# Reordering the first loads of a transformer layer: activations first, in two pieces, and the first weights behind them on one queue

## The chip, the cores and the metric

The kernel runs on all 8 NeuronCores of one Trainium2 chip. Each core computes one of 8 independent sequences with the same program and the same weights; the cores exchange nothing. The metric is device microseconds of the slowest core, as a median of runs. The profile shows one execution; a core's span is the time from its first to its last instruction.

## The reference

For each core, x has 1024 tokens of 256 numbers, all in f32. What is computed, cut to its core:

```python
# per sequence: S = 1024 tokens, D = 256, 16 heads of 16
y = layernorm(x) @ W1 + b1                  # 256 -> 768: per head q, k, v
w = softmax(causal(q @ k.T / 4))            # per head
x = x + layernorm((w @ v) @ W2 + b2)
xn = layernorm(x)
s = sigmoid(xn @ gate_w.T)                  # 16 experts, the best 8 of s + expert_bias are kept
y = sum over 16 experts of combine * down(silu(gate(xn)) * up(xn))  +  one shared expert
x = x + layernorm(y)
```

## The kernel before

**Stages.** The 1024 tokens are two tiles of 512 (`NT` = 2), and a tile is four blocks of 128 (`SUB` = 4). The tile `x` holds both in SBUF for the whole run. The kernel first takes the layer norm of both tiles, transposes them on TensorE, and forms q and k of the first group of 4 heads; then comes attention (`ATTENTION`, an order made at build time by a small scheduler), then the experts (`EXPERTS`). Matrix products are made exact to f32 by splitting each operand in a high and a low part (`w1_hi`, `w1_lo`, `xT_hi`, `xT_lo`) and adding three products.

**Engines and order.** Each engine has one stream of instructions, written by hand in its own block (`block.sync` for SP, which issues most DMAs, `block.gpsimd` for POOL, `block.vector` for DVE, `block.scalar` for ACT, `block.tensor` for PE). An engine runs its stream strictly in order; a wait on a semaphore holds back everything behind it. The change does not touch the order that the scheduler made.

**The start, engine by engine.** The first loads are issued with no wait: on SP's queue the first tile of x (L496, 512 KB), the identity that the transposes need (L497), the second tile of x (L498), the placing matrices (L499) and the expert bias (L500); on ACT's queue W1 (L903, 768 KB into `w_stage`), the bias of q and k (L904) and the bias of v (L905, 128 KB, into a part of `probs` that is unused until attention). Then, for the first tile:

- DVE: `x_moments(0)` (L675) waits for the tile and takes the statistics of its four blocks (L295, L301); then the low part of W1 (L680, which waits for the high part); then `x_moments(1)`; then `split_x(0)`, the low part of the transposed first tile (L686); then three small casts (L714).
- POOL: `root(0)` (L306 to L312) turns the moments into scale and shift; `root(1)` the same for the second tile; then 18 memsets (L610), in order, that fill the stacked key and query tiles.
- ACT: the high part of W1 (L939, waits for W1), then the normalized first tile (L317), then the high part of the transposed tile (L914), then the placing matrices (L943), then the second tile's normalization.
- PE: transposes of the first tile (L1026), two q/k products of 12 matmuls each in all (L274), transposes of the second tile, its two products, 24 placing matmuls (L1054), then attention.

When the products of the other heads are stored in DRAM and the row maxima of the first group are known, SP loads the key and query stacks of the other groups (`load_stacks(2, NG)`: the waits at L519 and the one behind it on the 18 fills, the DMAs at L530 and L527). The next score matmuls of PE wait for that load.

**Names in the rows.** `norm_x_*` belongs to the first layer norm, `normed` is the normalized tile, `banks` is PSUM, `k_stack` and `q_stack` are the stacked keys and queries, `qk_scratch` is their copy in DRAM.

Of the kernel before, what the change touches and what calls it, by code (L numbers as in the profile page):

```python
# [17 lines left out]
P = 128  # L18
EPS = 1e-5
S, D, H, DH = 1024, 256, 16, 16  # L20
TILE = 512
NT = S // TILE
# [305 lines left out]
def build(nc, x_in, w1_in, b1c_in, b1v_in, w2_in, gate_in, ebias_in, w_in, ident_in, masks_in,  # L328
# [4 lines left out]
    with ExitStack() as es:  # L333
        def sb(name, shape, dt=F32):
            return es.enter_context(nc.sbuf_tensor(name, shape, dt))

        def sem(name):
            return es.enter_context(nc.semaphore(name))


        x = sb("x", [P, NT, SUB, D])
# [7 lines left out]
        w1s = stage[:, 0].rearrange("p (c n) -> p c n", c=KC)  # L349
# [33 lines left out]
        bv = pt[:, PROBS - 1, 0, 0:D]  # L383
# [49 lines left out]

            return ps[:, step.bank].rearrange("p (h n) -> p h n", h=len(par))[:, :, c0:c1]

        s_x = [sem(f"x_loaded{t}") for t in range(NT)]
        s_id, s_w1, s_b1, s_mask, s_eb = (sem(n) for n in (
            "ident_loaded", "w1_loaded", "b1_loaded", "masks_loaded", "expert_bias_loaded"))
        norms = [Norm(sb, sem, n, exponent) for n in ("norm_x", "norm_z", "norm_x1", "norm_y")]
        n_x, n_z, n_x1, n_y = norms  # L440
# [23 lines left out]
        def uses(n):  # L464

            return [m for m in range(n) if ORDER[m][1] == ORDER[n][1]]

        last_use = {w: max(n for n, (w_, _) in enumerate(ORDER) if w_ == w) for w in range(NW)}
        LOADS = 3 * 2 * (NT + 1) * 16
        FILLS = 6  # L470
# [21 lines left out]
        with nc.Block() as block:  # L492

            @block.sync
            def _(sp):
                sp.dma_start(x[:, 0], x_in[0:TILE, :].rearrange("(s p) d -> p s d", p=P)).then_inc(s_x[0], 16)  # L496
                sp.dma_start(ident[:], ident_in).then_inc(s_id, 16)  # L497
                sp.dma_start(x[:, 1], x_in[TILE:2 * TILE, :].rearrange("(s p) d -> p s d", p=P)).then_inc(s_x[1], 16)  # L498
                sp.dma_start(place_stage, place_in.rearrange("p a m -> p (a m)")).then_inc(s_place, 16)  # L499
                sp.dma_start(eb[:], ebias_in).then_inc(s_eb, 16)  # L500
                sp.wait_ge(s_w1l, 1)
                sp.dma_start(masks_stage, masks_in).then_inc(s_mask, 16)
# [83 lines left out]
                for half in range(2 * NT):  # L586
                    t, subs = half // 2, slice(half % 2 * SUB // 2, (half % 2 + 1) * SUB // 2)
# [84 lines left out]
            def _(dve):  # L672

                def x_moments(t):
                    dve.wait_ge(s_x[t], 16)  # L675
                    n_x.moments(dve, t, lambda s: x[:, t, s])

                x_moments(0)
                dve.wait_ge(s_w1h, 1)
                dve.tensor_tensor(w1[1], w1s, w1[0].bitcast(F32), ALU.subtract).then_inc(s_w1l, 1)  # L680
                x_moments(1)

                def split_x(t):
# [46 lines left out]
                    last.then_inc(s_vc, 1)  # L730

                dve.wait_ge(s_vones, 1)

                def z_moments(t, z):
                    n_z.moments(dve, t, lambda s: z[:, s], lambda s: dve.wait_ge(s_z, SUB * t + with_bank(s)))
# [17 lines left out]
                def split(w, a):  # L753

                    dve.wait_ge(s_es[w % STAGES], 16 * (w // STAGES + 1))
                    freed = max(n for n, (g, _) in enumerate(HALVES) if g * HG <= 3 * w + 2)
                    dve.wait_ge(s_pv, key_count(freed + 1))
                    dve.tensor_copy(wh[:, w, a], es_[w % STAGES][:, a]).then_inc(s_eh, 1)
                    dve.wait_ge(s_eh, 3 * w + a + 1)
                    dve.tensor_tensor(wl[:, w, a], es_[w % STAGES][:, a], wh[:, w, a].bitcast(F32), ALU.subtract  # L760
                                      ).then_inc(s_el, 1)
# [123 lines left out]
                for step in EXPERTS:  # L885
# [9 lines left out]
                    if step.kind == "finish":  # L895
                        t, = step.args
# [3 lines left out]

            @block.scalar
            def _(act):
                act.dma_start(w1s, w1_in).then_inc(s_w1, 16)  # L903
                act.dma_start(bc[:], b1c_in).then_inc(s_b1, 16)  # L904
                act.dma_start(bv, b1v_in).then_inc(s_b1, 16)  # L905

                def normed(t):
                    after(act, s_xT, KC * t)
                    n_x.apply(act, t, lambda s: x[:, t, s], lambda s: xn[:, s])
# [6 lines left out]
                def round_qk(n, src):  # L916
                    t, c = QK_ORDER[n]
                    act.wait_ge(s_q, n + 1)
                    if n == QK_FIRST:
                        act.wait_ge(s_qkst, STORED[0])  # L920
                        act.wait_ge(s_pl, NT * PLACES)
                    act.activation(qk[0][:, c // 2, t * TILE:(t + 1) * TILE], src, ACT.Identity,
                                   bias=bc[:, c:c + 1]).then_inc(s_qh, 1)
# [18 lines left out]
                act.wait_ge(s_place, 16)  # L942
                act.activation(place_flat, place_stage, ACT.Copy).then_inc(s_placer, 1)  # L943
                normed(1)
                act.wait_ge(s_b1, 32)
                round_qk(0, ps[:, 2])
                round_qk(1, ps[:, 3])
                round_x(1)
# [51 lines left out]
                for step in EXPERTS:  # L1000
# [11 lines left out]
                    if step.kind == "finish":  # L1012
                        t, = step.args
# [4 lines left out]
            def _(pe):  # L1018
# [25 lines left out]
                def place_stacks(t):  # L1044

                    rows = slice(0, HG * DH)
                    pe.wait_ge(s_ql, 2 * t + 2)
                    for i, (which, _) in enumerate(places()):
                        m = t * PLACES + i
                        before = m - len(PLACE_BANKS)  # L1050
                        if before >= 0:
                            pe.wait_ge(s_pd if before % 2 else s_pa, before // 2 + 1)
                        for part in range(2):
                            last = pe.matmul(ps[:, PLACE_BANKS[m % len(PLACE_BANKS)]], place[:, 2 * i + part],  # L1054
                                             qk[part][rows, which, t * TILE:(t + 1) * TILE], start=part == 0,
                                             stop=part == 1)
                        last.then_inc(s_pl, 1)
# [72 lines left out]
                for step in ATTENTION:  # L1130
# [45 lines left out]
                    if step.kind == "maxima":  # L1176
                        n, = step.args
                        if HALVES[n][1]:
                            pe.wait_ge(s_merged, sum(qh for _, qh in HALVES[:n + 1]))
                        else:  # L1180
                            pe.wait_ge(s_mx, first_count(n))
                        pe.transpose(ps[0:2 * PAIRS * SUB, step.bank, 0:P], mx[:, n % 2, 0], ident[:]).then_inc(s_mT, 1)
# [97 lines left out]
```

## Time and profile before

| | value |
|---|---|
| median of 3 runs | 547.19 us (547.01 to 547.76) |
| profiled execution, its own time | 547.12 us |
| its slowest core's span | 544.2 us (core 4) |
| spans of the 8 cores | 541.2 to 544.2 us |
| busy, core 4 | PE 492.4 us (90%), DVE 356.8, ACT 201.4, POOL 176.1 |

The profiled execution took 547.12 us and its longest span is 544.2 us, so 2.9 us lie around the span. PE is busy for 90% of the span; the rest of its time is mostly at the start, before its first instruction, and around 80 us, where it waits for the stacks. How to read the rows further down: a row of the timeline begins with the start in us from the span's first instruction and the duration; `x4` behind a row means four instructions merged into one row; what ended an engine's idle time stands in square brackets.

### The profile page before, as it was taken

Reading aid. Unit: us, or ns where it says so; the run is one execution under the profiler, and the core shown is the slowest. Engines: PE = TensorE matmul, PEld = TensorE weight load, DVE = VectorE, ACT = ScalarE, POOL = GpSimd, SP = SyncE. Lnnn points to the kernel's source line nnn. Section 1 sums busy time; section 2 is a strip of 40 time slices with the busy share of each in tenths; the row PEclk is TensorE's granted clock in tenths of the full one; section 3 lists DMA queues with packets and bytes.
Section 4 is the critical chain, followed back from the end, with each engine's and each line's share of the span. In section 5 each row is a group of like instructions: output and inputs, shape, how many; then the busy total and the mean of one; then the engine's idle time right before and its main releaser. Section 6 shows DMA issues by size and latency. Waiting matters only on the chain.

```text
span 544.2 us, 7804 instructions; the slowest of 8 cores (541.2 to 544.2 us)
## 1 busy us (share of the span) xinstructions
PE 492.4 (90%) x2940; PEld 391.2 (72%) x2940; DVE 356.8 (66%) x714; ACT 201.4 (37%) x365; POOL 176.1 (32%) x199
## 2 busy tenths in 40 slices
PE   0579984999899989999999999999999999999992
PEld 0459664476676745469878888888888888888881
DVE  1557982458986594445949766656667566676666
ACT  2542131655456367832413232322323223222233
POOL 1997000112211150221304883245532355310002
PEclk9989996999999999999999999999999999999997
DMA  7038893300200010300000311111011110000002
GB/s 178 10 88 168 193 125 46 120 3 4 61 4 3 2 59 4 118 2 1 2 0 2 116 59 59 58 59 59 4 56 59 59 59 0 1 2 0 1 0 77
DMA packets 13916, 26.13 MB, mean 48 GB/s; under 512 B 5388, under 2 KB 8088, under 8 KB 13880
## 3 DMA queue, kind: packets, MB, share of 16 engines
q1 hardware_dynamic: 13192, 24.65, 17.9%
q10 hardware_dynamic: 432, 0.92, 0.7%
q0 software_dynamic: 256, 0.08, 0.4%
q8 instruction: 23, 0.38, 0.3%
q14 instruction: 13, 0.11, 0.1%
HBM read 21.14 MB, written 4.19 MB: 47 GB/s over the span
## 4 chain that ended last, share of the span: by engine, by line
PE 78%; DVE 8%; DMA 6%; ACT 3%; issue 2%; SPq 2%; POOL 1%; ACTq 0%; POOLq 0%
PE banks L274 56%; PE banks L1076 12%; PE banks L1173 6%; DMA k_stack<-qk_scratch 4%; PE banks L1078 2%; DVE max L853 2%; DMA x<-in_x 2%; ACT probs L985 1%; PE banks L1054 1%; SPq L530 1%; PE banks L1026 1%; DVE probs L799 1%; ACT normed L317 1%; DVE norm_x_stats L744 0%; SPq L564 0%
## 5 line engine op out<-in xcount | busy, mean ns | idle before, releaser
L274 PE MATMUL banks<-xT_hi,k_stack 128*128 128x512 f32 x544 | 176.6, 396 | 1.1 <-issue 0.8
L274 PEld LDWEIGHTS banks<-xT_hi,k_stack 128*128 128x128 f32 x544 | 102.3, 188 | 24.7 <-issue 1.7
L853 DVE TENSOR_REDUCE max<-banks 128x1 f32<-128x512 f32 (+3 forms) x160 | 93.6, 626 | 40.2 <-PE banks L1078 29.9
L985 ACT ACTIVATE probs<-banks 128x512 f32<-128x512 f32 (+2 forms) x160 | 82.3, 559 | 85.8 <-PE banks L1078 70.7
L274 PE MATMUL banks<-xT_lo,k_stack 128*128 128x512 f32 x272 | 107.5, 395 | 0.0
L274 PEld LDWEIGHTS banks<-k_stack 128*128 128x128 f32 x816 | 101.9, 190 | 4.3 <-DVE k_stack L783 0.9
L274 PE MATMUL banks<-k_stack 128*128 128x256 f32 x816 | 103.2, 282 | 0.8 <-DVE k_stack L783 0.7
L1007 ACT ACTIVATE probs<-banks 128x512 f32<-128x512 f32 x68 | 40.5, 598 | 162.4 <-PE banks L274 162.3
L777 DVE SCALAR_TENSOR_TENSOR probs<-probs,banks 128x512 f32<-128x512 f32 x68 | 46.7, 687 | 81.8 <-ACT probs L1007 81.7
L643 POOL TENSOR_TENSOR k_stack<-w_stage,one 128x512 fp32r<-128x512 f32 x39 | 44.7, 1146 | 114.1 <-PE banks L274 114.1
L1076 PE MATMUL banks<-k_stack,q_stack 128*128 128x512 f32 (+2 forms) x192 | 68.0, 399 | 11.1 <-DMA k_stack<-qk_scratch 9.0
L1076 PE MATMUL banks<-q_stack,k_stack 128*128 128x512 f32 (+2 forms) x192 | 68.9, 404 | 1.8 <-DVE max L853 1.3
L274 PEld LDWEIGHTS banks<-xT_lo,k_stack 128*128 128x128 f32 x272 | 51.2, 188 | 10.9
L1011 ACT ACTIVATE k_stack<-probs 128x512 fp32r<-128x512 f32 x68 | 42.7, 628 | 35.7 <-DVE probs L779 35.7
L1076 PEld LDWEIGHTS banks<-q_stack,k_stack 128*128 128x128 f32 x192 | 35.8, 192 | 26.8 <-DVE max L853 9.7
L1076 PEld LDWEIGHTS banks<-k_stack,q_stack 128*128 128x128 f32 x192 | 36.2, 192 | 25.9 <-issue 14.1
L799 DVE SCALAR_TENSOR_TENSOR probs<-banks,combine,probs 128x256 f32<-128x256 f32 x128 | 53.0, 475 | 2.4 <-PE banks L274 2.4
L647 POOL TENSOR_TENSOR k_stack<-w_stage,k_stack 128x512 fp32r<-128x512 f32 x39 | 50.7, 1300 | 3.0
L783 DVE TENSOR_TENSOR k_stack<-probs,k_stack 128x512 fp32r<-128x512 f32 x68 | 48.9, 722 | 3.0
L779 DVE SCALAR_TENSOR_TENSOR probs<-probs,banks 128x512 f32<-128x512 f32 x68 | 46.7, 687 | 2.3
L1173 PE MATMUL banks<-probs,v 128*32 128x512 f32 (+3 forms) x384 | 41.0, 500 | 2.8 <-ACT probs L985 2.0
L630 POOL DMA_DIRECT2D sums<-attn_raw x8 | 5.9, 741 | 79.3 <-ACT attn_raw L999 79.3
(117 smaller groups left out, 456.8 us busy)
## 6 DMA issues: line engine op xcount, KB each, us to landing
w_stage<-in_w SPq DMA_DIRECT2D x17, 768.0 KB, 4.4
q_stack<-qk_scratch SPq DMA_DIRECT2D x12, 128.0 KB, 6.9
k_stack<-qk_scratch SPq DMA_DIRECT2D x6, 256.0 KB, 17.1
x<-in_x SPq DMA_DIRECT2D x2, 512.0 KB, 11.1
qk_scratch<-qk_hi SPq DMA_DIRECT2D x4, 256.0 KB, 6.3
qk_scratch<-qk_lo SPq DMA_DIRECT2D x4, 256.0 KB, 6.4
out<-x SPq DMA_DIRECT2D x4, 256.0 KB, 2.3
w_stage<-in_w ACTq DMA_DIRECT2D x1, 768.0 KB, 8.2
```

Source lines behind the costliest of these rows:

```text
L274: last = pe.matmul(out, a(c), b(c), start=(c == 0 and n == 0), stop=(c == chunks - 1 and n == 2))
L643: pool.tensor_tensor(wh[:, r, a].rearrange("p c n -> p (c n)"), es_[w % STAGES][:, a].rearrange("p c n -> p (c n)"), one[:].broadcast_to(( ...
L647: pool.tensor_tensor(wl[:, r, a], es_[w % STAGES][:, a], wh[:, r, a].bitcast(F32), ALU.subtract).then_inc(s_el, 1)
L777: dve.scalar_tensor_tensor(v[:, k], th[:, k], 1.0, ps_g[:, k], ALU.add, ALU.mult).then_inc(s_g, 1)
L779: dve.scalar_tensor_tensor(h[:, r, k], v[:, k], 0.5, ps_u[:, k], ALU.mult, ALU.mult).then_inc(s_h, 1)
L783: dve.tensor_tensor(hl[:, r, k], h[:, r, k], hh[:, r, k].bitcast(F32), ALU.subtract).then_inc(s_hl, 1)
L799: dve.scalar_tensor_tensor(y[:, t, s], ps_y(t)[:, s], combine[:, t, s, w - 1:w], y[:, t, s], ALU.mult, ALU.add).then_inc(s_acc, 1)
L853: dve.tensor_reduce(m[:, par[0]:par[-1] + 1, pr, i % SUB], heads(step, par, 0, seen(n, i, part)), AX.X, ALU.max).then_inc(s_mx, 1)
L985: act.activation(pt[:, key % PROBS, 2 * pr + par[0]:2 * pr + par[-1] + 1, 0:w], heads(step, par, wide - w, wide), ACT.Exp, scale=float(DH) ...
L1011: act.activation(hh[:, n % 2, k], h[:, n % 2, k], ACT.Copy).then_inc(s_hh, 1)
L1076: last = pe.matmul(o, lhs(par), rhs(par), start=True, stop=mask_at is None)
L1173: last = pe.matmul(po[hd * SLOT:(hd + 1) * SLOT, TILE - w:TILE], vs[:, j, col:col + SLOT], pt[:, key % PROBS, hd, 0:w], start=j == 0, stop ...
```

## The change

It splits the load of the first tile of x into two DMAs of two blocks (256 KB) each, with a semaphore for each half, moves the load of W1 from ACT's queue to SP's, directly behind these two and ahead of the identity, and moves the bias of v from ACT's queue to SP's, behind the placing matrices and with a semaphore of its own. DVE waits for each half of the first tile ahead of the blocks that lie in it, and for the bias of v at the end of its start-up code.

```diff
-        s_x = [sem(f"x_loaded{t}") for t in range(NT)]
+        s_x = [sem(f"x_loaded{t}") for t in ("0a", "0b", "1")]
+        s_bv = sem("b1_of_v_loaded")
...
             def _(sp):
-                sp.dma_start(x[:, 0], x_in[0:TILE, :].rearrange("(s p) d -> p s d", p=P)).then_inc(s_x[0], 16)
+                for q in range(2):
+                    sp.dma_start(x[:, 0, 2 * q:2 * q + 2], x_in[2 * q * P:2 * (q + 1) * P, :].rearrange(
+                        "(s p) d -> p s d", p=P)).then_inc(s_x[q], 16)
+                sp.dma_start(w1s, w1_in).then_inc(s_w1, 16)
                 sp.dma_start(ident[:], ident_in).then_inc(s_id, 16)
-                sp.dma_start(x[:, 1], x_in[TILE:2 * TILE, :].rearrange("(s p) d -> p s d", p=P)).then_inc(s_x[1], 16)
+                sp.dma_start(x[:, 1], x_in[TILE:2 * TILE, :].rearrange("(s p) d -> p s d", p=P)).then_inc(s_x[2], 16)
                 sp.dma_start(place_stage, place_in.rearrange("p a m -> p (a m)")).then_inc(s_place, 16)
+                sp.dma_start(bv, b1v_in).then_inc(s_bv, 16)
                 sp.dma_start(eb[:], ebias_in).then_inc(s_eb, 16)
...
                 def x_moments(t):
-                    dve.wait_ge(s_x[t], 16)
-                    n_x.moments(dve, t, lambda s: x[:, t, s])
+                    n_x.moments(dve, t, lambda s: x[:, t, s], lambda s: dve.wait_ge(s_x[2 if t else s // 2], 16))
...
                 dve.wait_ge(s_vones, 1)
+                dve.wait_ge(s_bv, 16)
...
             def _(act):
-                act.dma_start(w1s, w1_in).then_inc(s_w1, 16)
                 act.dma_start(bc[:], b1c_in).then_inc(s_b1, 16)
-                act.dma_start(bv, b1v_in).then_inc(s_b1, 16)
...
-                act.wait_ge(s_b1, 32)
+                act.wait_ge(s_b1, 16)
```

SP's stream at the start of the program, before (`in_w` is W1 here, `in_place` the placing matrices, `in_b1v` the bias of v):

```order
L496 DMA x<-in_x 128x4x256
L497 DMA ident<-in_ident 128x128
L498 DMA x<-in_x 128x4x256
L499 DMA w_stage<-in_place 64x1536
L500 DMA bias_expert<-in_ebias 128x16
L502 DMA w_stage<-in_masks 128x128
```

And SP's stream now:

```order
L498 DMA x<-in_x 128x2x256 x2
L500 DMA w_stage<-in_w 128x1536
L501 DMA ident<-in_ident 128x128
L502 DMA x<-in_x 128x4x256
L503 DMA w_stage<-in_place 64x1536
L504 DMA probs<-in_b1v 128x256
L505 DMA bias_expert<-in_ebias 128x16
L507 DMA w_stage<-in_masks 128x128
```

The identity, the second tile of x and all that follows now stand behind W1 on the same queue, and the first tile of x is two DMAs.

ACT's stream at its start, before:

```order
L903 DMA w_stage<-in_w 128x1536
L904 DMA bias_qk<-in_b1c 128x6
L905 DMA probs<-in_b1v 128x256
L939 ACT_TABLE_LOAD
L939 ACTIVATE w_hi<-w_stage 128x1536
L317 ACTIVATE normed<-x,norm_x_shift,norm_x_rstd 128x256 x4
```

And now:

```order
L908 DMA bias_qk<-in_b1c 128x6
L942 ACT_TABLE_LOAD
L942 ACTIVATE w_hi<-w_stage 128x1536
L317 ACTIVATE normed<-x,norm_x_shift,norm_x_rstd 128x256 x4
L917 ACTIVATE xT_hi<-banks 128x512 x2
```

Two of ACT's three loads are gone; the high part of W1 still stands ahead of the normalization of x.

## Rows read from the trace of the kernel before

**Rows 1.** Spans of three cores, with the mean granted TensorE clock.

```profile
core 0: 541.6 us, clock 0.982
...
core 4: 544.2 us, clock 0.982
...
core 7: 543.9 us, clock 0.978
```

**Rows 2.** Chain that ended last, core 4: start us, duration us, what.

```profile
0.73 10.39 DMA x<-in_x
...
16.43 0.61 ACT normed L317
...
19.92 0.52 DVE xT_lo L686
...
21.35 5.12 PE banks L274 x12
...
60.63 0.02 SPq L519
...
68.59 19.97 DMA k_stack<-qk_scratch
...
88.70 0.55 PE banks L1076
```

**Rows 3.** Timeline of core 4, start of the program.

```profile
2.25 1.43 SPq L499 DMA_DIRECT2D w_stage<-in_place  x1
...
8.97 1.48 ACT L939 ACTIVATE w_hi<-w_stage 128x1536 fp32r<-128x1536 f32 x1 [5.54 <-DMA w_stage<-in_w]
...
12.88 1.73 DVE L680 TENSOR_TENSOR w_lo<-w_stage,w_hi 128x1536 fp32r<-128x1536 f32 x1
...
14.52 1.40 DVE L295 BATCH_NORM_STATS2 norm_x_stats<-x 128x6 f32<-128x256 f32 x4
...
15.96 0.38 DVE L301 BATCH_NORM_AGGREGATE norm_x_meanvar<-norm_x_stats 128x2 f32<-128x6 f32 x4
...
50.21 1.81 POOL L610 MEMSET q_stack<- 32x2048 f32 x1
```

**Rows 4.** Stretches of core 4: busy time of each engine, last two DMA share and GB/s.

```profile
0.00:5.00 5.00, 0.00 (x0) 0.00 (x0) 0.00 (x0) 1.28 (x1) 2.27 (x7) 1.00 0.53 116
0.00:8.00 8.00, 0.00 (x0) 0.00 (x0) 0.00 (x0) 1.28 (x1) 2.27 (x7) 1.00 0.66 150
0.00:10.00 10.00, 0.00 (x0) 0.00 (x0) 0.00 (x0) 2.31 (x2) 2.27 (x7) 1.00 0.74 189
...
9.00:10.00 1.00, 0.00 (x0) 0.00 (x0) 0.00 (x0) 1.00 (x1) 0.00 (x0) 1.00 1.10 362
```

**Rows 5.** First 5 us of core 4 by DMA queue: packets, MB, share (q1 SP's, q10 ACT's).

```profile
q10 hardware_dynamic: 84, 0.52, 41.5%
q1 hardware_dynamic: 60, 0.06, 11.7%
```

**Rows 6.** Loads by tile, core 4: issuing queue, count, KB, median us to landing.

```profile
w_stage<-in_w SPq DMA_DIRECT2D x17, 768.0 KB, 4.4
...
w_stage<-in_place SPq DMA_DIRECT2D x1, 384.0 KB, 12.2
```

**Rows 7.** The loads of the two tiles of x, core 4: us from issue to landing.

```profile
DMA to landing us min/median/max: 10.4/11.1/11.7
```

**Rows 8.** Timeline of core 7, DVE: second tile's statistics and the low part.

```profile
13.22 1.41 DVE L295 BATCH_NORM_STATS2 norm_x_stats<-x 128x6 f32<-128x256 f32 x4 [0.43 <-DMA x<-in_x]
...
18.09 1.29 DVE L686 TENSOR_TENSOR xT_lo<-banks,xT_hi 128x512 fp32r<-128x512 f32 x2 [3.05 <-ACT xT_hi L914]
```

**Rows 9.** Timeline of core 0, DVE: the low part of the first tile.

```profile
17.92 1.29 DVE L686 TENSOR_TENSOR xT_lo<-banks,xT_hi 128x512 fp32r<-128x512 f32 x2 [3.59 <-ACT xT_hi L914]
```

**Rows 10.** Stretches of core 7 as in group 4; third number from the end: granted clock.

```profile
30.00:32.00 2.00, 2.00 (x6) 1.54 (x5) 0.73 (x1) 0.69 (x1) 1.92 (x2) 0.50 0.00 0
38.00:42.00 4.00, 3.06 (x11) 2.38 (x10) 1.52 (x3) 0.69 (x1) 3.82 (x3) 0.63 0.59 132
```

## The prediction

> **What bounds the kernel now.** I read the cores first, then the chain of waits, then the start of the timeline, and last the DMA traffic of the first 10 us. PE is busy for 90% of the span, so only two things can be worth time here: work taken off PE, or a start that comes earlier. The change takes nothing off PE; the question is the start.
>
> The chain that ended last begins with a wait of 10.39 us for the first tile of x [rows 2]. It has no slack from there on: the moments (DVE, POOL), `normed` on ACT from 16.43, the transposes, the low part `xT_lo` on DVE from 19.92, the first q/k product of PE from 21.35, and so on to the release of the stack load at 60.63 (SP, L519) and its landing at 88.56, after which PE goes on at 88.70 [rows 2]. The reader is to see that every link is an event, none a fixed time, so an earlier x moves them all.
>
> Whether a shift at the start reaches the end can be read off the cores, because x lands on them at different times. Take the start of the first `xT_lo` as the mark, M. Core 0 has M = 17.92 and a span of 541.6, core 4 19.92 and 544.2, core 7 18.09 and 543.9 [rows 1 to 3, 8, 9]. Span minus M is 523.7, 524.3 and 525.8: two cores that differ by 2.0 us in M differ by 2.6 in the span. Core 7 is the odd one: in two stretches, 30 to 32 and 38 to 42 us, its TensorE was granted 0.50 and 0.63 of its 2.4 GHz [rows 10], and it has the lowest mean clock [rows 1]. So a core's span is M plus 524 to 526, and the change is worth what it does to M on the slowest core.
>
> Why x is late: both tiles of x stand on SP's queue, W1 on ACT's, and both queues feed the same DMA engines. In the first 5 us ACT's queue moved 0.52 MB in 84 packets, SP's 0.06 MB in 60 [rows 5]. That is 6 KB a packet for W1 and 1 KB for x, so W1 gets nearly all the bytes: it is there at 8.97, while x comes at 11.12 [rows 2, 3]. Before ACT can use x it must have W1, and DVE, POOL and ACT then need 16.43 - 11.12 = 5.3 us more; W1's work (1.48 us on ACT) hides in this.
>
> **The change, part by part.** M is set by the latest of four gates. X is the landing of x's second half, W that of W1, V that of the second tile of x.
>
> - POOL's gate, from x. Landing to `normed` is now 5.3 us; with halves only two of the four statistics (1.40 us in all [rows 3]) come behind the last landing, so 4.6; `normed` to M is 19.92 - 16.43 = 3.5. M = X + 8.1.
> - ACT's gate, from W1: `w_hi` 1.48, which stands ahead of `normed` in ACT's order, then the same 3.5. M = W + 5.0.
> - DVE's gate, from W1: `w_lo` stands behind `w_hi` and ahead of the second tile's statistics and of `xT_lo`. 1.48 + 1.64 (12.88 to 14.52) + 1.82 (14.52 to the end of 15.96 + 0.38) [rows 3]. M = W + 5.0 as well.
> - The second tile's gate: M = V + 1.8, if V is later than W + 3.1. Now V costs nothing on core 4, but 0.43 us of waiting on core 7 [rows 8].
>
> So the wait changes its place: W1 was early and hidden behind x, now x is early and W1 is what ACT and DVE wait for.
>
> The landings are not in the trace and I bound them by bytes. x's first tile is 0.52 MB, with W1 1.31 MB, and with the identity and the second tile 1.90 MB. On core 4, 0.58 MB had moved by 5 us, 1.20 by 8 and 1.89 by 10 (116, 150 and 189 GB/s times the stretch) [rows 4]. The mean engine would thus be through x at about 4.7, through W1 at 8.3 and through the second tile at 10.0, and these are lower bounds as long as the total rate stays. The slowest of the DMA engines lags: the first tile landed at 11.12 and the second at about 13.5 (an issue some 0.5 us ahead of the one at 2.25 plus the 11.7 of the longer one) [rows 3, 7], both some 3 us after the mean. Since x and W1 together were in at 11.12, with the identity and other loads competing, 11.1 is the upper bound of W, and 13.5 that of V, which now has fewer bytes beside it (v's bias is behind it). I take the middle for W, 9.7, and for V 12.6, nearer to what it does now; X is bounded by 4.7 and by W less W1's share, I take 5.2.
>
> M on core 4: POOL 13.3, W1 14.7, second tile 14.4. So **M = 14.7 instead of 19.92, 5.2 us earlier**. Core 7 is 1.8 us earlier now, and its statistics waited for the second tile until 13.2 [rows 8]; with W 9.7 less some 1 us and V 0.8 us under the 13.2, M is 14.2 instead of 18.09, 3.9 earlier.
>
> One limit is worth a comparison. The stretch from 9 to 10 us moved 362 GB/s, but the 8 us from the start only 150 on the mean [rows 4]. The Trainium skill, "DMA: Bandwidth & Descriptors", Specifications, gives about 358 GB/s of HBM for a core while its neighbour also streams; by it the bytes of x and W1 take 3.7 us, an estimate, and the time would be that of the first rival, 540 to 541. The trace agrees in the stretch from 9 us and disagrees before (why, no row tells), and I go by the measured stretch.
>
> What costs nothing, and its cover. Two issues ahead of W1 on SP: the fourth issue begins at 2.25 now and the first at 0.73 [rows 2, 3], 0.5 us each, so W1's begins near 1.75, and its turn on the engines comes at 4.7. One issue held SP for 1.43 us [rows 3]; even two such holds end before the second tile's turn at 8.3. The placing matrices landed at 2.25 + 12.2 = 14.5 [rows 3, 6], and are needed by ACT behind `xT_hi`, which with M = 14.7 ends at about 15.2; if they came 2 us late, PE would still be busy with its first products. The identity stands behind W1 but is needed only behind `w_hi` and the first block of `normed`, 1.48 + 0.61 = 2.1 us after W. The masks are issued after `w_lo`, which ends 1.7 us earlier (W + 3.2 instead of 14.6), and their casts follow M. v's bias is needed only in attention, behind PE's placing matmuls. Of the 18 fills of POOL the last ended at 50.21 + 1.81 = 52.0 and the load waits until 60.6 [rows 2, 3]: 8.6 us of slack. They start after the second tile's moments, which at V + 1.8 move only 2 us; then they end near 50, ahead of L519 at about 55.4.
>
> Sum: core 4 ends at 14.7 + 524.3 = 539.0. Core 7 with its present clock ends at 14.2 + 525.8 = 540.0. Which core gets a second low stretch I can't foresee; that one of eight does is likely, so I take 539.9 for the slowest, and with the 2.9 us around the span **542.8 us**, against 547.12 of the profiled execution, which lies within 0.1 us of the median 547.19. That is 4.3 us or 0.8% faster.
>
> **Rivals.**
>
> - *The loads run at full rate from the start* (another size, same side). A load of 768 KB that has SP's queue to itself lands 4.4 us after its issue [rows 6], of which 2.2 are its bytes at 362 GB/s, and 2.2 the rest. So X is 0.73 + 1.45 + 2.2 = 4.4 and W 0.73 + 3.6 + 2.2 = 6.5, and POOL's gate is the last: M = 12.5, span 536.8 to 538.3, time 540 to 541. For it: nothing competes with x any more, and core 4's last stretch. Against it: the DMA engines moved 150 GB/s at a busy share of 0.66 in the first 8 us, and 362 at 1.10 later [rows 4], so a busy engine was a third slower at the start.
> - *The shift is lost before the end.* If the stack load were released by something that does not move, the time would stay at 547.2. The fills are the candidate, with 8.6 us of slack. Against it: cores 0 and 4 carry a 2 us difference to the end.
> - *One queue makes the second tile late* (slower). DVE takes the second tile's statistics ahead of `xT_lo`, in order, so M = V + 1.8. V stands behind x, W1 and the identity now, and nothing can overtake. It decides against the change when V passes 18.1, and by more than 0.2% (1.1 us) at 19.2; at V = 20.2 the time is 549.3. That needs the queue to move 1.90 MB at 110 GB/s or less. Against it: 189 GB/s over the first 10 us.
> - *W1 late, but not that late*: W beyond 11.1 or V beyond 14.3, M 16.1 or more, time 544.8 to 546.
>
> **How the numbers follow.** The forecast 0.77; full rate 0.10; W1 later 0.07; the shift lost 0.03; second tile late 0.03. The forecast's own ends: W = 8.3 and no core with a second low stretch, 13.3 + 524.3 + 2.9 = 540.5; W = 11.1 with one, 16.1 + 525.8 + 2.9 = 544.8. It holds nearly 8 in 10 alone; with a little of the first rival the range is 540.3 to 544.8. A change under 0.2% (1.1 us) can't be told from none. Faster 0.94 (forecast, full rate, later W1), same 0.03, slower 0.03.
>
> **What would show it.** The chain should begin with W1 or the second tile of x, no longer with the first; the first statistics should start in two pairs, near 5 us; ACT's `w_hi` should wait for W1 until 8.3 to 11.1 and `normed` follow at once, where now it waits for POOL; the first `xT_lo` should start at 13.3 to 16.1 on every core, and span minus that start stay at 523.7 to 526. The forecast is wrong if DVE idles before the second tile's statistics for more than 3 us, if span minus M grows beyond 526 (then a later stage took the shift back), or if more cores show two stretches of low clock.

## The result, and the profile after

The changed kernel takes 543.03 us (median of four runs, 542.63 to 544.32) against 547.10 of the kernel before on the same chip. The ratio is 0.9924, with a 95% interval from 0.9903 to 0.9945: 4.1 us less, where 4.3 were forecast. In some runs one die shows a lower granted clock and a longer span: ratios leave such runs out, and for e5 to e9 below, where every run is of this kind, the kernel before included, the time given is that of the slowest of the other die's four cores ("on the four cores"), which for the kernel before is 545.0 us (544.2 beside e9).

Pages and spans first. The profiled execution took 542.63 us; its slowest core is core 1 now, and 1.8 us lie around its span, where it was 2.9.

```profile
span 540.8 us, 7805 instructions; the slowest of 8 cores (538.3 to 540.8 us)
...
PE 493.1 (91%) x2940; PEld 391.5 (72%) x2940; DVE 354.4 (66%) x714; ACT 202.0 (37%) x365; POOL 174.9 (32%) x199
```

PE's busy time is what it was; the span lost time in which PE was idle. Spans and granted clock of four cores, to be put beside [rows 1]:

```profile
core 0: 539.5 us, clock 0.981
core 1: 540.8 us, clock 0.982
...
core 4: 539.7 us, clock 0.982
...
core 7: 538.8 us, clock 0.982
```

The chain of core 1, which ended last (start, duration, what; answers to [rows 2]):

```profile
2.71 11.49 DMA x<-in_x
14.22 1.42 DVE norm_x_stats L295 x4
...
17.36 5.41 PE banks L274 x12
...
65.06 19.54 DMA k_stack<-qk_scratch
```

It begins with the second tile of x, not with the first. The first product of PE starts at 17.36 (21.35 before), and the stack load at 65.06 (68.59 before). The shift at the start is 4.0 us, and 3.5 of them are still there 50 us later.

The start of core 1 in the timeline (answers to [rows 3]):

```profile
3.73 0.75 DVE L295 BATCH_NORM_STATS2 norm_x_stats<-x 128x6 f32<-128x256 f32 x2 [3.73 <-DMA x<-in_x]
4.65 0.75 DVE L295 BATCH_NORM_STATS2 norm_x_stats<-x 128x6 f32<-128x256 f32 x2 [0.17 <-DMA x<-in_x]
6.01 0.24 POOL L306 TENSOR_SCALAR norm_x_shift<-norm_x_meanvar 128x4 f32<-128x4 f32 x1 [3.21 <-DVE norm_x_meanvar L301]
7.75 0.20 POOL L312 TENSOR_TENSOR norm_x_shift<-norm_x_neg_mean,norm_x_rstd 128x4 f32<-128x4 f32 x1
10.06 1.48 ACT L942 ACTIVATE w_hi<-w_stage 128x1536 fp32r<-128x1536 f32 x1 [7.59 <-DMA w_stage<-in_w]
11.45 2.07 ACT L317 ACTIVATE normed<-x,norm_x_shift,norm_x_rstd 128x256 f32<-128x256 f32 x4
11.58 1.76 DVE L684 TENSOR_TENSOR w_lo<-w_stage,w_hi 128x1536 fp32r<-128x1536 f32 x1 [5.76 <-ACT w_hi L942]
14.22 1.41 DVE L295 BATCH_NORM_STATS2 norm_x_stats<-x 128x6 f32<-128x256 f32 x4 [0.89 <-DMA x<-in_x]
15.96 1.26 DVE L690 TENSOR_TENSOR xT_lo<-banks,xT_hi 128x512 fp32r<-128x512 f32 x2
```

The two halves of x are used from 3.73 and 4.65; scale and shift are ready at 7.95, 3.5 us ahead of `normed`, which follows `w_hi` with no wait behind it. ACT waited 7.59 us for W1: the wait has moved from x to W1. DVE then idles 0.89 us for the second tile, and on this core that is the last gate. On core 4, W1 is the last one, and the first `xT_lo` starts at 14.65 where it was 19.92:

```profile
9.60 1.48 ACT L942 ACTIVATE w_hi<-w_stage 128x1536 fp32r<-128x1536 f32 x1 [7.12 <-DMA w_stage<-in_w]
...
12.91 1.41 DVE L295 BATCH_NORM_STATS2 norm_x_stats<-x 128x6 f32<-128x256 f32 x4
...
14.65 1.25 DVE L690 TENSOR_TENSOR xT_lo<-banks,xT_hi 128x512 fp32r<-128x512 f32 x2
```

The gates of the prediction on every core, read in the same way (W and V as the starts of `w_hi` and of the second tile's statistics; W + 5.0 and V + 1.8 as it has them; us):

| core | W | V | W + 5.0 | V + 1.8 | M | span | span - M | M before |
|---|---|---|---|---|---|---|---|---|
| 0 | 10.23 | 13.42 | 15.2 | 15.2 | 15.15 | 539.5 | 524.4 | 17.92 |
| 1 | 10.06 | 14.22 | 15.1 | 16.0 | 15.96 | 540.8 | 524.8 | 18.55 |
| 2 | 9.50 | 13.18 | 14.5 | 15.0 | 14.92 | 538.7 | 523.8 | 18.59 |
| 3 | 8.92 | 12.20 | 13.9 | 14.0 | 13.94 | 539.6 | 525.7 | 17.98 |
| 4 | 9.60 | 12.91 | 14.6 | 14.7 | 14.65 | 539.7 | 525.1 | 19.92 |
| 5 | 9.55 | 12.75 | 14.6 | 14.6 | 14.47 | 538.3 | 523.8 | 17.60 |
| 6 | 9.98 | 13.17 | 15.0 | 15.0 | 14.90 | 540.1 | 525.2 | 17.37 |
| 7 | 10.12 | 13.31 | 15.1 | 15.1 | 15.04 | 538.8 | 523.8 | 18.09 |

M is 2.5 to 5.3 us earlier on the eight cores, most on core 4, which was the slowest. V + 1.8 is above W + 5.0 by 0.4 us or more only on cores 1 and 2; elsewhere the statistics stand where they do because `w_lo` has just ended.

The DMA rate at the start (core 4; busy time of each engine, last two DMA share and GB/s; answers to [rows 4]):

```profile
0.00:5.00 5.00, 0.00 (x0) 0.00 (x0) 1.19 (x4) 1.28 (x1) 2.27 (x7) 1.00 0.54 123
0.00:8.00 8.00, 0.00 (x0) 0.00 (x0) 1.88 (x8) 1.28 (x1) 3.97 (x11) 1.00 0.63 161
0.00:10.00 10.00, 0.00 (x0) 0.00 (x0) 1.88 (x8) 1.68 (x2) 3.97 (x11) 1.00 0.69 187
```

It is 123, 161 and 187 GB/s, and was 116, 150 and 189: the loads are in another order, at the same rate.

### The profile page after: what moved, and what is told of

Read it like the earlier page. It is cut to its first block, busy times and chain, and to the rows that moved or that the text cites. A ratio compares the mean times of both kernels' runs of the same rounds, so it can differ in the third digit from the quotient of the medians.

```text
span 540.8 us, 7805 instructions; the slowest of 8 cores (538.3 to 540.8 us)
## 1 busy us (share of the span) xinstructions
PE 493.1 (91%) x2940; PEld 391.5 (72%) x2940; DVE 354.4 (66%) x714; ACT 202.0 (37%) x365; POOL 174.9 (32%) x199
## 4 chain that ended last, share of the span: by engine, by line
PE 78%; DVE 8%; DMA 6%; ACT 2%; SPq 2%; issue 2%; POOL 1%; ACTq 0%; POOLq 0%
PE banks L274 56%; PE banks L1079 11%; PE banks L1176 6%; DMA k_stack<-qk_scratch 4%; DMA x<-in_x 2%; PE banks L1081 2%; DVE max L858 2%; ACT probs L988 1%; PE banks L1057 1%; SPq L535 1%; DVE probs L804 1%; DMA inverse_by_head<-inverse_parts 1%; DVE norm_x_stats L749 0%; SPq L569 0%; DVE norm_y_stats L295 0%
```

## The experiments

Each experiment starts from the changed kernel, and M is again the start of the first `xT_lo`. The first four (e1 to e4) ran on one chip (the kernel before: 547.27 us there). The next five (e5 to e9) ran on another one, on which the change itself was not measured, so they are read by M and by the waits, and by their time only against the kernel before.

**Is the split the gain?** The first tile in one DMA, all else as in the change.

```diff
-                for q in range(2):
-                    sp.dma_start(x[:, 0, 2 * q:2 * q + 2], ...).then_inc(s_x[q], 16)
+                sp.dma_start(x[:, 0], ...).then_inc(s_x[0], 16)
...
-                    n_x.moments(dve, t, ..., lambda s: dve.wait_ge(s_x[2 if t else s // 2], 16))
+                    n_x.moments(dve, t, ..., lambda s: dve.wait_ge(s_x[2 if t else 0], 16))
```

> The change, but with the first tile of x again in one DMA (order and queues as in the change). Theory A (W1 and the second tile of x are the last gates, the first tile has over 1 us of slack): 543.0 us, within 0.6 of the change; the first statistics start about 1 us later, the first xT_lo where it was (14 to 16). Theory B (the split is what helped): 545 or more.

Measured: 542.96 us, ratio 0.9931 [0.9908, 0.9954], M 13.3 to 16.4. Not told apart from the change: the split is not the gain. The first statistics start at 4.8 to 8.1 us, where the change has 3.7 to 4.5; I had expected about 1 us later, and on some cores it is over 3. The split has a small use that I had not seen. On core 1 of this run POOL's last step falls beside DVE's `w_lo`:

```profile
10.73 1.76 DVE L682 TENSOR_TENSOR w_lo<-w_stage,w_hi 128x1536 fp32r<-128x1536 f32 x1 [1.76 <-ACT w_hi L940]
...
10.91 1.64 POOL L312 TENSOR_TENSOR norm_x_shift<-norm_x_neg_mean,norm_x_rstd 128x4 f32<-128x4 f32 x1
...
12.58 2.07 ACT L317 ACTIVATE normed<-x,norm_x_shift,norm_x_rstd 128x256 f32<-128x256 f32 x4 [1.88 <-POOL norm_x_shift L312]
```

The step takes 1.64 us instead of 0.20, and `normed` waits for it. In the change POOL is done before `w_lo` starts on every core.

**The split alone.** W1 and the bias of v back on ACT's queue.

```diff
-                sp.dma_start(w1s, w1_in).then_inc(s_w1, 16)
...
-                sp.dma_start(bv, b1v_in).then_inc(s_bv, 16)
...
             def _(act):
+                act.dma_start(w1s, w1_in).then_inc(s_w1, 16)
                 act.dma_start(bc[:], b1c_in).then_inc(s_b1, 16)
+                act.dma_start(bv, b1v_in).then_inc(s_bv, 16)
```

> The split alone: the first tile in two DMAs on SP, W1 and both biases on ACT's queue as before. Theory A: x still starves behind W1's large packets, the second half lands near 9 to 11 us, time 546.5 to 547.3. Theory B (the split is what helped): 543 to 545.

Measured: 546.73 us, ratio 0.9994 [0.9977, 1.0011], M 16.8 to 18.4. No change that can be measured. Core 4:

```profile
7.39 1.48 ACT L942 ACTIVATE w_hi<-w_stage 128x1536 fp32r<-128x1536 f32 x1 [3.96 <-DMA w_stage<-in_w]
...
9.49 0.75 DVE L295 BATCH_NORM_STATS2 norm_x_stats<-x 128x6 f32<-128x256 f32 x2 [1.01 <-DMA x<-in_x]
...
17.61 1.29 DVE L688 TENSOR_TENSOR xT_lo<-banks,xT_hi 128x512 fp32r<-128x512 f32 x2 [2.77 <-ACT xT_hi L917]
```

W1 is early, the second half of x comes at 9.49, as late as one DMA did on most cores before. So x is early only when W1 does not compete with it from the start. The bias of v moved too; e4 shows that it is not the reason.

**One queue, W1 ahead of x.**

```diff
             def _(sp):
+                sp.dma_start(w1s, w1_in).then_inc(s_w1, 16)
                 for q in range(2):
...
-                sp.dma_start(w1s, w1_in).then_inc(s_w1, 16)
```

> The change with one swap: W1 ahead of the two halves of x, all on SP's queue. Theory A (order decides): W1 is there near 7 us, the second half of x where W1 was (9 to 10.2), and the moments and POOL's steps then come behind it: first xT_lo at 16 to 18, 2 us later than in the change, time 544.5 to 546.5. Theory C (it is one queue instead of two that helped, not the order): 543.0, as the change.

Measured: 545.67 us, ratio 0.9967 [0.9951, 0.9982], M 15.9 to 18.3: by the ratio 1.8 us of the gain, not 4. Core 4:

```profile
6.61 1.48 ACT L942 ACTIVATE w_hi<-w_stage 128x1536 fp32r<-128x1536 f32 x1 [4.15 <-DMA w_stage<-in_w]
...
8.46 0.75 DVE L295 BATCH_NORM_STATS2 norm_x_stats<-x 128x6 f32<-128x256 f32 x2 [0.53 <-DMA x<-in_x]
...
9.83 1.54 POOL L306 TENSOR_SCALAR norm_x_shift<-norm_x_meanvar 128x4 f32<-128x4 f32 x1 [7.03 <-DVE norm_x_meanvar L301]
...
16.59 1.29 DVE L690 TENSOR_TENSOR xT_lo<-banks,xT_hi 128x512 fp32r<-128x512 f32 x2 [3.58 <-ACT xT_hi L917]
```

The order on the queue matters: behind the landing of x's second half stand 8.1 us of work here (8.46 to 16.59), behind that of W1 only 5.0, so x must be the first.

**The bias of v beside, on ACT's queue.**

```diff
-                sp.dma_start(bv, b1v_in).then_inc(s_bv, 16)
...
                 act.dma_start(bc[:], b1c_in).then_inc(s_b1, 16)
+                act.dma_start(bv, b1v_in).then_inc(s_bv, 16)
```

> The change with the bias of v back on ACT's queue at the start, so 128 KB compete with x. Theory A: the bytes ahead of W1 grow by a tenth, W1 and the second tile land about 0.3 to 0.6 us later: 543.2 to 543.8. Rival (the place of this bias is nothing): 543.0.

Measured: 543.51 us, ratio 0.9935 [0.9911, 0.9958]; not told apart from the change. The second half of x came at 5.05 to 7.4 instead of 5.9 at the latest (6.59 on core 4), but it had slack up to W1, which came at 8.8 to 11.0. So the bias's place at the end is worth nothing that can be measured.

**More bytes ahead of W1.** The placing matrices (384 KB) between x and W1; run as e5, and again as f3 on a third chip, with the change itself beside it (f1).

```diff
+                sp.dma_start(place_stage, ...).then_inc(s_place, 16)
                 sp.dma_start(w1s, w1_in).then_inc(s_w1, 16)
...
-                sp.dma_start(place_stage, ...).then_inc(s_place, 16)
```

> A dose: the change with the placing matrices (384 KB) moved ahead of W1 on SP's queue. Theory A (W1 and the second tile, counted in bytes, set the start): at the 0.17 to 0.19 MB a us of the first 10 us both land about 2.0 us later, M goes to 16 to 18, time 544.6 to 545.6. Rival (W1 has slack behind the moments): 543.0, as the change.

> The dose again, for the same reason: placing matrices ahead of W1. Theory A: M rises by 1 to 2 us over the change (16.0 to 16.5 in the earlier run against 13.9 to 16.0), time 0.5 to 2 us over the change. Rival: within 0.4 of the change.

> The change itself once more, so that the next two are compared with it on one chip. 542.5 to 543.6, 0.7 to 0.9% under the kernel before.

Measured: e5 541.8 us on the four cores, 3.2 under the kernel before, `w_hi` at 11.1 to 11.2. On the third chip (kernel before 546.94): the change 543.15, ratio 0.9924 [0.9903, 0.9945]; with the matrices ahead 545.04, ratio 0.9960 [0.9944, 0.9975], M 15.7 to 16.9. Core 4 of the latter:

```profile
11.09 1.48 ACT L942 ACTIVATE w_hi<-w_stage 128x1536 fp32r<-128x1536 f32 x1 [8.62 <-DMA w_stage<-in_w]
...
16.00 1.26 DVE L690 TENSOR_TENSOR xT_lo<-banks,xT_hi 128x512 fp32r<-128x512 f32 x2
```

x is as early as in the change, W1 is later by 2 us (9.03 on core 4 of the change beside it), and about half the gain is gone: what now decides is the landing of W1, and it comes later with more bytes ahead of it.

**Fewer bytes in what is waited for.** Only the third of W1 that the first q and k need is loaded behind x (the columns of W1 laid out so that q and k of the first group lie together); the rest follows behind the placing matrices, and its high and low parts are made in a second step, which those who use it wait for. Run as e6, and again as f2 beside f1 and f3.

```diff
-                sp.dma_start(w1s, w1_in).then_inc(s_w1, 16)
+                sp.dma_start(w1s[:, :, 0:D], w1_in[:, :, 0:D]).then_inc(s_w1, 16)
...
                 sp.dma_start(place_stage, ...).then_inc(s_place, 16)
+                sp.dma_start(w1s[:, :, D:], w1_in[:, :, D:]).then_inc(s_w1b, 16)
```

> The change with less ahead: only the third of W1 that the first products use (256 of 768 columns, put first) is loaded behind x, the rest behind the second tile and the placing matrices, and split in high and low later. Theory A: the third lands near 7, the second tile near 10 to 11.5, M falls to 12.5 to 13.5, time 541.0 to 541.8. Rival (the shift is now lost at a later gate, or the two added pieces of work hurt): 542.8 or more.

> The kernel with a third of W1 ahead again (it ran on a chip whose first die was slow throughout; on its other die spans were 534.7 to 537.8). Theory A: 1.5 to 2.5 us under the change on the same chip, 540.5 to 541.8. Rival (the better spans were that chip's): within 0.6 of the change.

Measured: e6 538.65 us on the four cores, 6.35 under the kernel before, M 12.2 to 13.3. Beside the change 542.17 us, ratio 0.9913 [0.9892, 0.9934]: less than the kernel before, but not told apart from the change (0.9924), though M is 13.35 on the mean of its cores against 14.60. The gain that I expected over the change, 1.5 to 2.5 us, is not there: the two ratios differ by 0.6 us, which these runs don't tell from nothing. Core 1 of f2, the last to start:

```profile
8.30 0.63 ACT L948 ACTIVATE w_hi<-w_stage 128x512 fp32r<-128x512 f32 x1 [5.83 <-DMA w_stage<-in_w]
...
13.06 1.41 DVE L295 BATCH_NORM_STATS2 norm_x_stats<-x 128x6 f32<-128x256 f32 x4 [3.41 <-DMA x<-in_x]
...
14.80 1.25 DVE L693 TENSOR_TENSOR xT_lo<-banks,xT_hi 128x512 fp32r<-128x512 f32 x2
```

W1 is 1.3 us earlier than on this core of the change beside it (9.62), but DVE then waits 3.41 us for the second tile. The next gate takes over: the second tile's statistics stand ahead of `xT_lo`.

**The second tile's gate taken away.** Its statistics behind `split_x(0)`.

```diff
-                x_moments(1)
...
                 split_x(0)
+                x_moments(1)
```

> The change with DVE taking the second tile's statistics behind the first low part instead of ahead of it. Theory A: the second tile stops being a gate, M is W + 5.0 on every core (15.1 instead of 16.0 on the slowest core of the change), time 542.2 to 542.9. Rival: the second tile's scale and shift come later and PE waits for its transposes, 543.5 or more.

Measured: 541.9 us on the four cores, 3.1 under the kernel before. M is 13.7 to 14.6 there, but span minus M grows to 526.0 to 528.5. A part of this is the clock's: three of the four cores have a mean of 0.975 to 0.978; the fourth, with 0.981, has the 526.0. Core 5:

```profile
14.09 1.29 DVE L689 TENSOR_TENSOR xT_lo<-banks,xT_hi 128x512 fp32r<-128x512 f32 x2 [1.59 <-ACT xT_hi L917]
15.29 1.40 DVE L295 BATCH_NORM_STATS2 norm_x_stats<-x 128x6 f32<-128x256 f32 x4
...
19.33 2.08 ACT L317 ACTIVATE normed<-x,norm_x_shift,norm_x_rstd 128x256 f32<-128x256 f32 x4 [3.42 <-POOL norm_x_shift L312]
```

The second tile's normalization comes at 19.33 now, with ACT idle for 3.42 us before it (16.69 and 0.46 on this core of the change), and the second transposes behind it. The stall is moved, not removed.

**Does an early x alone bring the gain?** W1 back on ACT's queue, issued only when the first half of x has landed.

```diff
-                sp.dma_start(w1s, w1_in).then_inc(s_w1, 16)
...
                 act.dma_start(bc[:], b1c_in).then_inc(s_b1, 16)
+                act.wait_ge(s_x[0], 16)
+                act.dma_start(w1s, w1_in).then_inc(s_w1, 16)
```

> W1 on ACT's queue again, but issued when the first half of x has landed (near 4 us). Theory A (what is moved ahead of what decides, not which queue): W lands at 9 to 10.5, the second tile near 12.5 to 13.5, time 542.6 to 543.6. Theory C (the single queue is what helped): 545 or more.

Measured: 544.2 us on the four cores, 0.8 under the kernel before; `w_hi` at 12.9 to 15.0, M 17.8 to 19.9 (all eight cores). I had expected W1 at 9 to 10.5, and that is a miss. x is as early as in the change (3.9 to 5.0) and nearly all the gain is gone. Core 4, the issue and the wait:

```profile
3.90 0.36 ACTq L909 DMA_DIRECT2D w_stage<-in_w  x1
...
13.46 1.48 ACT L943 ACTIVATE w_hi<-w_stage 128x1536 fp32r<-128x1536 f32 x1 [7.88 <-DMA w_stage<-in_w]
```

And the DMA queues of this core from 6 to 8 us (packets, MB, share of 16 engines; q1 is SP's, q10 ACT's):

```profile
q1 hardware_dynamic: 303, 0.53, 106.0%
q10 hardware_dynamic: 2, 0.01, 2.9%
```

W1 was issued at 3.90, and by 8 us two of its packets had moved. SP's queue, which had the identity, the second tile and the placing matrices in it by then, had the engines to itself. Is that the later issue, or what was already queued?

**The same, with SP's later loads held back as well.** Against the run before, SP has one wait more.

```diff
+                sp.wait_ge(s_x[0], 16)
                 sp.dma_start(ident[:], ident_in).then_inc(s_id, 16)
```

> W1 on ACT's queue behind the first half of x, as in the earlier run where it got its first bytes only some 4 us after its issue, but now SP too holds the identity, the second tile and the rest until that half has landed, so both queues are loaded at the same time. Theory D (a load issued late waits behind what the other queue already has in flight): W lands at 9.5 to 11, the second tile at 12.5 to 14.5, time 543 to 544.5. Rival (a load on ACT's queue starts late by itself): W at 13 or later, 546 or more.

Measured: 541.0 us on the four cores, 3.2 under the kernel before; `w_hi` at 9.1 to 12.1, M 14.5 to 17.0 (all eight cores). Core 4, issue and wait, and its queues from 6 to 8 us:

```profile
4.01 0.36 ACTq L910 DMA_DIRECT2D w_stage<-in_w  x1
...
12.07 1.48 ACT L944 ACTIVATE w_hi<-w_stage 128x1536 fp32r<-128x1536 f32 x1 [6.39 <-DMA w_stage<-in_w]
```

```profile
q10 hardware_dynamic: 65, 0.40, 75.5%
q1 hardware_dynamic: 102, 0.05, 13.1%
```

W1 was issued at the same time as in the run before, and on this core it moves nothing from 4 to 6 us in either. But from 6 to 8 us it moves 0.40 MB here and 0.01 MB there. So it was not the time of the issue but what the other queue already held. Core 4 gains least by this: `w_hi` starts at 12.07 instead of 13.46, on core 5 at 9.24 instead of 14.46. So a gain of 3.2 us can be had with two queues.

## Why the prediction was right, and where it was not

**The bound and the mark** held. An event chain led from the start to the end: span minus M is 523.8 to 525.7, forecast 523.7 to 526. Over 88 core spans (all traces but that of e7; of e5, e6, e8 and e9 the four cores) the span goes with M at a slope of 0.97 (correlation 0.87), and the middle of span minus M is 524.5. The rival that the shift is lost before the end is out.

**ACT's gate, W1.** W was forecast at 9.7 on core 4 and is 9.60, M at 14.7 and is 14.65. By e5 and f3 (W later, gain smaller), e3 (W earlier, x later) and e8 (x early, W late, gain gone) this gate is shown, not only argued. The full-rate rival needed W at 6.5; the first 8 us still move 161 GB/s. That W was met within 0.1 us is luck, as it was the middle between two bounds: the eight cores have 8.9 to 10.2, and in f1, the change once more, core 4 has 9.03 and core 3 has 11.53, above the upper bound of 11.1, with M at 16.45, later than the latest M forecast, 16.1.

**x** was forecast at 5.2. Its second half came at 4.65 to 5.92 on the five cores on which DVE waited for it, and by 4.8 on the other three.

**POOL's gate was mis-sized**: X + 8.1 should have been X + 6.8 (scale and shift done at 7.95 on core 1, where x landed at 4.65, and 3.5 from `normed` to M). I took the span from landing to `normed` over from the kernel before, where POOL's first step ran beside `w_lo` (12.88 to 14.61 [rows 3]) and took 1.54 us, here in the timeline of core 4 of the kernel before:

```profile
13.16 1.54 POOL L306 TENSOR_SCALAR norm_x_shift<-norm_x_meanvar 128x4 f32<-128x4 f32 x1 [10.36 <-DVE norm_x_meanvar L301]
```

Now the same row takes 0.24. It cost the forecast nothing, since this gate is not the last.

**The second tile's bound failed on the slowest core.** V was bounded by 13.5 and taken as 12.6, from rows of core 4. There the tile was in by 12.91, without a wait. Core 1, which the prediction did not work out, got it only at 14.22, where it overtook W1 by 0.9 us and set the longest span. That is the mechanism of the slower rival in a small size; its point of decision, 18.1, is far off.

**Core 7 and the clock.** M was forecast at 14.2 and is 15.04, with W at 10.1 instead of 8.7. The second low stretch of the clock that I allowed for one core is not what made the slowest core of this execution: core 7 has a mean clock of 0.982 now, and core 1, the slowest, has 0.982 too. The slowest core lies 1.1 us above core 4 because of its second tile, not of the clock. But in two of the four runs of the change (543.09 and 544.32 us) the slowest core has a mean clock of 0.978 or 0.977. Of the 88 spans above, the 13 with a mean clock under 0.980 have a middle of span minus M of 526.6, the others 524.4, so the allowance belonged in the sum.

**The sum** was right by two misses that cancel: the slowest span is 540.8 and not 539.9, and 1.8 us lie around it and not 2.9. That is luck: the 2.9 was taken from one execution, and over the runs on record the time around the span is 1.8 to 3.3 us in the kernel before, 2.0 in the middle. Why it differs, no row tells.

**The covers** held: the identity, the masks, the fills and the bias of v show up in no wait of the chain. That the bias's place costs nothing e4 shows; for the placing matrices, DMA issues and fills the trace alone speaks.

## What to carry to other kernels

When two queues feed the same DMA engines, look at how the bytes are shared: here the load with the larger packets took most of them (0.52 MB in 84 packets against 0.06 MB in 60). If the other load has the longer work behind it, the simplest remedy is to put both on one queue in the order of the work behind them. Then ask which landing is the last one: here it went from x to W1, for about 4 us, and with a smaller W1 to the second tile, for too little to be told from nothing. Read such a mark on every core, since the slowest core after a change need not be the slowest before it, nor wait for the same thing.

## What the runs showed of the hardware that I had not expected

A small step of POOL takes six to eight times as long beside a two-input subtraction of DVE: 1.54 and 1.64 us beside `w_lo`, 0.24 and 0.20 without it. In the run with one DMA POOL's step ends at 12.55, when `w_lo` ends at 12.49. The Trainium skill, "SBUF — State Buffer", SBUF: two separate sides, says that DVE and GpSimd share one pair of ports as an exclusive lock, held for the whole instruction, also by a DVE operation with two SBUF inputs against a GpSimd one that reads SBUF. The trace agrees.

A load that is issued on ACT's queue 4 us into the program, when SP's queue already holds several, gets 2 packets from 6 to 8 us against 303 of SP's (core 4 of e8); with SP's loads issued at the same time it gets 65 in that stretch against 102 (core 4 of e9). In both it gets none from 4 to 6 us. The Trainium skill, "DMA: Bandwidth & Descriptors", Queues, rings and completion order, says that each DMA engine goes round between the queues that have work, a packet at a time. The kernel before, where both queues were loaded from the start, agrees roughly (84 and 60 packets [rows 5]). With one queue loaded earlier the measurement does not show it (2 and 303), and it decides; whether W1 had work at the engines by then no row tells, and what held it back stays open.
